# Macaron block on one core: a reciprocal root one scatter earlier on GpSimd, and the product with the output weights behind the first gate product

### What is the reference?

```python
def ffn(x):                      # 8 routed experts, the best 2 of each token, and a shared one
    shared = (silu(x @ shared_gate.T) * (x @ shared_up.T)) @ shared_down.T
    logits = x @ router_w.T + routing_bias
    scores, indices = top_k(sigmoid(logits), 2)
    scores = scores / sum(scores)
    w = zeros((t, 8)).at[arange(t)[:, None], indices].add(scores)
    g = silu(einsum('th,ehi->tei', x, gate_w))
    u = einsum('th,ehi->tei', x, up_w)
    return shared + einsum('tei,eih,te->th', g * u, down_w, w)

def attn(x):                     # no softmax: phi(a) = silu(a) + 1
    q, k, v = x @ Wq.T + bq, x @ Wk.T, x @ Wv.T + bv      # in 16 heads, q and k scaled
    kv = einsum('bhtd,bhte->bhde', phi(k), v)
    return heads_joined(einsum('bhtd,bhde->bhte', phi(q), kv)) @ Wo.T + bo

x = x + 0.5 * ffn(layernorm(x))
x = x + attn(layernorm(x))
x = x + 0.5 * ffn(layernorm(x))
```

### Which lines change?

`POWER_AFTER` goes from 5 to 4: in `ffn_tile` of the second feed-forward, GpSimd's power for a later tile stands behind the fourth of a tile's eight scatters. In the merged stage TensorE's `times_wo` stands behind the `gate_up` of the first half, ahead of which it stood, and ScalarE's `kvo_out`, the copy of its result, stands behind the `silu` of that half. No work is added or left out.

```diff
-POWER_AFTER = 5
+POWER_AFTER = 4
@@ act, middle()
                     if g:
                         route_silu(1, i - LAG_G)
+                    if g:
+                        silu(tiles + i - LAG_G, 0)
                     if attn:
                         kvo_out(i)
-                    if g:
-                        silu(tiles + i - LAG_G, 0)
                     if tr:
                         high((FFN, 1, i - LAG_T))
@@ pe, middle()
                     if g:
                         ranks(1, i - LAG_G)
+                    if g:
+                        gate_up(tiles + i - LAG_G, 0, (i - LAG_G) % XT_RING)
                     if attn:
                         times_wo(i)
-                    if g:
-                        gate_up(tiles + i - LAG_G, 0, (i - LAG_G) % XT_RING)
                     if tr:
                         transpose_x((FFN, 1, i - LAG_T))
```

### Where does the old version spend its time?

How to read it: one execution, slowest core, us unless ns; L and a number is a source line. 1 busy time by engine, 2 the same in 40 slices (tenths; PEclk the granted TensorE clock), 3 DMA queues, 4 the chain that set the end, 5 groups by cost and what they waited for, 6 DMA issues and landing times.

```text
span 842.4 us, 17877 instructions
## 1 busy us (share of the span) xinstructions
PE 700.6 (83%) x5201; PEld 656.4 (78%) x5201; DVE 562.3 (67%) x1811; ACT 492.5 (58%) x898; POOL 545.5 (65%) x576
## 2 busy tenths in 40 slices
PE   4477877713999999997779898998968999999991
PEld 3476776612999999997668787887757999999991
DVE  6778775800557787875677777787783557767672
ACT  4364534201777777777557666766323777777770
POOL 1457777773677777776046575657663777777774
PEclk9787968965999999999689999999887999999996
DMA  9322211222344455543101111111113356666654
GB/s 283 101 68 84 65 55 52 82 74 67 88 136 127 152 153 155 153 153 103 50 26 42 36 43 40 41 37 45 42 61 99 105 151 182 184 188 186 185 152 128
DMA packets 61633, 87.84 MB, mean 104 GB/s; under 512 B 12834, under 2 KB 43428, under 8 KB 61540
## 3 DMA queue, kind: packets, MB, share of 16 engines
q1 hardware_dynamic: 44260, 51.02, 21.3%
q0 software_dynamic: 17280, 35.69, 12.7%
HBM read 43.75 MB, written 42.91 MB: 103 GB/s over the span
## 4 chain that ended last, share of the span: by engine, by line
PE 59%; DVE 12%; POOL 11%; issue 8%; ACT 6%; DMA 3%; SPq 0%; POOLq 0%; DVEq 0%; ACTq 0%
PE y_bank L832 14%; POOL x_rows L477 10%; PE g_bank L694 6%; PE g_bank L695 5%; PE g_bank L696 5%; PE u_bank L696 5%; PE u_bank L694 5%; PE u_bank L695 5%; PE y_bank L759 2%; PE route_bank L807 2%; ACT send L540 2%; ACT xn L525 2%; PE tr_bank L807 2%; PE tr_bank L708 2%; DVE stats L959 2%
## 5 line engine op out<-in xcount | busy, mean ns | idle before, releaser
L489 POOL DMA_INDIRECT y_rows<-send,y_to x284 | 276.5, 973 | 115.3 <-issue 71.8
L477 POOL DMA_INDIRECT x_rows<-send,send_to x256 | 248.9, 972 | 152.0 <-issue 69.5
L593 ACT ACTIVATE slot_gu<-w_gu 128x1024 fp32r x142 | 150.3, 1059 | 48.4 <-issue 46.3
L1274 DVE TENSOR_TENSOR h<-silu_g,u_bank 128x512 f32<-128x512 f32 x142 | 97.6, 687 | 112.1 <-ACT silu_g L607 106.5
L832 PE MATMUL y_bank<-w_dn,h 128*128 x1136 | 150.1, 275 | 0.1
L832 PEld LDWEIGHTS y_bank<-w_dn,h 128*128 128x128 f32 x1136 | 139.2, 191 | 0.4 <-issue 0.4
L694 PE MATMUL g_bank<-xT_hi,slot_gu 128*128 128x256 f32 x284 | 93.4, 329 | 0.9 <-DVE xT_lo L1265 0.2
L607 ACT ACTIVATE silu_g<-g_bank 128x512 f32<-128x512 f32 x142 | 82.3, 579 | 1.7 <-PE g_bank L696 1.7
L759 PEld LDWEIGHTS y_bank<-w_dn,h 128*128 128x128 f32 x512 | 68.6, 210 | 15.7 <-issue 13.1
L695 PE MATMUL g_bank<-xT_lo,slot_gu 128*128 128x256 f32 x284 | 80.4, 283 | 0.0
L696 PE MATMUL u_bank<-xT_hi,slot_gu 128*128 128x256 f32 x284 | 80.2, 282 | 0.0
(11 more groups left out here) (204 smaller groups left out, 1635.9 us busy)
## 6 DMA issues: line engine op xcount, KB each, us to landing
send<-x_rows SPq DMA_DIRECT2D x142, 130.0 KB
y_pair<-y_rows SPq DMA_DIRECT2D x32, 512.0 KB
y_rows<-send,y_to POOLq DMA_INDIRECT x284
x<-x_in SPq DMA_DIRECT2D x16, 256.0 KB, 7.2
x_rows<-send,send_to POOLq DMA_INDIRECT x256
out<-x SPq DMA_DIRECT2D x16, 256.0 KB
w_raw<-w_experts SPq DMA_DIRECT2D x9, 256.0 KB, 3.4
x_rows<-pad SPq DMA_DIRECT2D x16, 130.0 KB, 2.5
```

What stands on the lines that cost most here:

```text
L477: pool.indirect_dma_start(x_rows, bass.IndirectOffsetOnAxis(ap=send_to[b % SEND_TO_RING][:, w, k:k + 1], axis=0), send[ring_of(f, t)][:, w ...
L489: pool.indirect_dma_start(y_rows, bass.IndirectOffsetOnAxis(ap=y_to[k][:, j:j + 1], axis=0), y_out[k][:, j, :], None).then_inc(y_sent[k], 16)
L593: act.activation(slot_gu[n % 2][:].rearrange("p a n -> p (a n)"), w_gu[:, bass.ds(e, 1)].rearrange("p e a n -> p (e a n)").bitcast(F32), A ...
L1274: dve.tensor_tensor(h[par][0][:], silu_g[par][:], u_bank[par][:], ALU.mult).then_inc(slot_h_done, 1)
```

### How fast was the old version?

| | |
|---|---|
| median of 3 runs | 843.31 us (842.34 to 844.14) |
| the profiled execution's own time | 844.1 us |
| its span | 842.4 us |
| busy: TensorE matmul, VectorE, ScalarE, GpSimd | 83%, 67%, 58%, 65% |
| GpSimd scatters of token rows (L477) | 256, 972 ns each |
| chain that ended last, by engine | PE 59%, DVE 12%, POOL 11%, issue 8%, ACT 6%, DMA 3% |

### What was predicted before the run?

No engine is full; VectorE's work order, with waits for GpSimd, ScalarE and TensorE, sets the merged stage's pace. Savings of 8.4 + 11 = 19.4 us, less about 3 us, gave 843.3 - 16.3 = 827 us, range 820 to 836.

### What happened to the run time?

Change in run time: -2.4%.

The changed kernel takes 824.06 us (median of 8 runs, 819.89 to 826.04) against 843.57 us before (841.49 to 845.27) measured beside it: a ratio of 0.9763, 95% interval 0.9743 to 0.9783, which is 19.5 us faster. The profiled execution has a span of 823.9 us against 842.4 us.

A forecast was written before the change was run, and what follows sets the result against it.

The forecast's parts named there:

- both waits that the change was aimed at: VectorE's waits in the merged stage over 14 turns: 9.5 us for the power, 15.5 us for the first silu.
- The power: GpSimd's power in the merged stage: starting one scatter earlier removes about 1.2 us of VectorE's wait seven times, 8.4 us.
- The gate product ahead of the output-weight product: TensorE, merged stage: gate product fills the 1.98 us wait, so VectorE's 1.61 us silu wait vanishes in some 7 turns, 11 us.
- The two terms: Merged stage: savings from the earlier power, 8.4 us, and the earlier gate product, 11 us, add to 19.4 us.
- the next wait: ScalarE's normalisation and the scatters become the next wait in some turns, taking about 3 us off the gain.
- The later copy of the output-weight product: ScalarE's copy before the attention product: expected to lose nothing; opposing case 8.6 us lost, 852 us; slower given 0.03.

### Why was the prediction right?

The forecast was 827 us (820 to 836), and the measured time is 824.06 us against 843.57 us. The sign and the size held, and both waits that the change was aimed at did hold the kernel back. What each part was worth, and in what way, did not come out as forecast: the waits for the power shrank by only 3.2 us in all (9.5 to 6.3 us), and the gain came as shorter turns.

**The main cause.** In the middle of the merged stage a turn took 13.66 us on average before and takes 12.17 us after where nothing disturbs it, 12.36 us on average; 1.3 us in each of some 14 turns is 18 of the 19.5 us. The turn is a loop: VectorE's row tails (the last steps of the router) release GpSimd's scatters, the power of the normalisation's variance stands among those scatters, and VectorE's shift waits for the power before it can go on to the masking, the router and the next row tails. With the power behind the fifth scatter a turn came down to about 13.15 us and no further in the two runs that mended something else: with the products swapped alone it was 13.14 us, and with nothing changed but TensorE's wait filled with matmuls whose result is overwritten 13.17 us. With the power behind the fourth it is 12.17 us with the products swapped and 12.27 us without. That is about 0.9 to 1.0 us of each turn. The other 0.5 us (13.66 to 13.15) went with TensorE's slow stretches, told next. In the turns between, VectorE waited 1.4 to 1.6 us for the first silu; in the turns that waited for the power, it had waited for ScalarE ahead of the row tails, so that the first scatter came 6.59 us behind the shift, against 6.03 us with the products swapped alone:

```profile
480.28 0.69 DVE L1026 TENSOR_TENSOR attn_xT_lo<-tr_bank,attn_xT_hi 128x512 fp32r<-128x512 f32 x1 [0.60 <-ACT attn_xT_hi L516]
```

**The power was to give 8.4 us, seven times 1.2 us.** That was the term at fault: too small by half. Moved alone it took the kernel from 843.1 to 826.1 us, 17.0 us; on top of the swapped products it took it from 835.8 to 824.1 us, 11.7 us. The prediction counted the wait that the shorter loop removes in every second turn and held the rest of the turn fixed. But the late power also made the masked heads late, so that TensorE stood idle for 1.98 us, and behind that gap its granted clock was 0.50. The output-weight product then took 1.23 us instead of 0.71, and the gate product 2.77 instead of 1.65 (494.44 to 497.21 before; 480.20 to 481.85 in the turn ahead of it, at the full clock): 0.52 + 1.12 = 1.64 us, about the 1.61 us for which VectorE then waited for the first silu. With the earlier power alone the gap is 0.5 to 0.7 us in most turns, the clock stays at 1.00, and the silu wait is gone from these turns with the gate product in its old place.

**The gate product ahead of the output-weight product was to give 11 us through the silu wait.** The wait did vanish, but that was worth 7.3 us alone (843.1 to 835.8 us), because VectorE then waited 1.73 us for the power in every turn, where before it had done so in every second. On top of the earlier power it is worth 2 us by the medians (826.1 to 824.1 us); the intervals of the two ratios overlap (0.9764 to 0.984 and 0.9743 to 0.9783), so that rest is not resolved. That the clock, and not the place of the product, made the silu late was tested by leaving both parts of the change out and filling TensorE's wait with seven matmuls whose result is overwritten: 842.3 to 838.3 us, with the clock at 1.00 from 455 to 575 us and equal turns. The silu wait fell from 1.6 us in every second turn to 0.4 to 0.6 us in every turn; that this rest comes from the 0.7 us by which the extra matmuls delay the product is likely but not shown. The kernel before gives a hint of what the clock costs by itself: of its 21 runs beside the experiments twenty took 839.8 to 845.7 us at a mean granted clock of 0.901 to 0.911, and one took 835.2 us at 0.924, as fast as with the products swapped (835.8 us). No trace of that run was kept, so where it kept its clock is not known.

**The two terms were added, 19.4 us.** The sum agrees with the 19.5 us measured, but partly by luck: alone the parts give 17.0 and 7.3 us, 24.3 us in all, and together 19.5. Both close the same gap of TensorE, so its price is paid back only once; that this comes near the forecast sum is chance.

**About 3 us were taken off for the next wait, ScalarE's normalisation and the scatters.** The next wait is there: each turn still waits 0.47 us for the power behind the scatters. With the power behind the third scatter that wait went, VectorE waited 0.8 us for ScalarE's copy of the attention tile instead, behind ScalarE's normalisations, and the time stayed at 824.2 us with turns of 12.1 us. So ScalarE's limit, which the prediction had named, was only about 0.1 us per turn away. TensorE's own work is near too: in the changed kernel it is busy for 116.64 of 120 us, about 11.8 of the 12.17 us of a turn (an estimate from that line, since the profile models the ends of matmuls):

```profile
455.00:575.00 120.00, 116.64 (x830) 103.73 (x830) 103.78 (x391) 86.20 (x192) 85.64 (x88) 0.99 0.13 44
```

**The later copy of the output-weight product was to cost nothing.** The trace bears it out: VectorE's wait for the attention product fell from 4.3 us in eight waits (420 to 640 us before) to 0.7 us in one (420 to 622 us after).

### What carries over to other kernels?

When a wait lies in a loop that closes once per turn, find the whole loop and price its shortening per turn, not per wait that the trace of the old state shows: other turns may hide the same loop behind another wait, as here every second turn did behind that for the first silu. Before crediting a late matmul to its place in the order, look at the granted clock behind the idle gap in front of it; a shorter gap can be worth more than a better place. Two parts that close the same gap do not add.

### What did the hardware show that was not expected?

In the kernel before, five gaps of TensorE of 1.97 to 1.99 us each had the output-weight product behind them at 1.22 to 1.23 us, the pace of the low clock. A sixth of the same length, at the end of the stage, did not:

```profile
601.59 0.71 PE L881 MATMUL y_bank<-attn_raw,kv_sb 128*128 128x128 f32 x4 [1.98 <-DVE kv_sb L1322]
```

Here the clock was still 1.00 over the product and fell behind it, to 0.56 from 602.40 to 605.00 us. With the power alone moved, gaps of 0.45 to 1.32 us in the same place left the granted clock at 1.00, from 455 us to the end of the attention turns. The clock also fell once in the changed kernel with no such gap in front:

```profile
490.00:494.00 4.00, 3.65 (x28) 3.07 (x27) 3.73 (x13) 2.12 (x5) 2.15 (x3) 1.00 0.12 37
494.00:498.00 4.00, 4.00 (x14) 3.21 (x14) 3.38 (x17) 1.71 (x3) 3.36 (x4) 0.57 0.21 69
```

TensorE had been busy for 3.65 of the 4.00 us ahead, as it had been for 3.66 us one turn earlier (478.00 to 482.00), behind which the clock stayed at 1.00; now it was 0.57 for the next 4 us. The turn behind it took 13.47 us instead of 12.17. One such fall between 455 and 575 us also stands in the traces of the new order alone and of the power behind the third scatter, and none in those of the power alone and of the filled wait, which keep the old order. The runs do not settle why.

GpSimd's span for a scatter is not its price: it is 0.96 us in the rows, while successive scatters start 484.11 - 482.84 = 1.27 us apart, and that spacing, with which the prediction had reckoned (0.96 + 0.30 = 1.26 us), counts in the loop: from the first scatter to the power it is 6.05 us behind five scatters (480.45 to 486.50 with the new order alone) and 4.77 us behind four (480.32 to 485.09 in the changed kernel). The Trainium skill ("Perfetto Trace Analysis", GPSIMD Engine Instruction) says to time this engine by the start-to-start spacing of consecutive instructions and not by the reported duration; the trace agrees.
